# Block-diagonal content products, spread reciprocals, a narrower corner, and two expert steps exchanged

## The chip, the cores and the metric

One core of a Trainium2 chip runs the kernel. The core has a matrix engine (TensorE, PE in the profile, with its weight loads as PEld), a vector engine (VectorE, DVE), an activation engine (ScalarE, ACT), GpSimd (POOL), and SyncE (SP), which issues most DMA transfers. The engines have a queue each and wait for one another by semaphores. The metric is the time of one execution on the device, in microseconds (us).

## The reference

The input is an image of 16x16 positions with 192 channels, taken as 256 tokens. Three blocks follow one another, each with a residual addition:

```python
x = x + conv_attention(group_norm(x))   # 12 heads of 16; q, k, v by depthwise 3x3 convolutions and a layer norm;
                                        # softmax(q k / 4 + rel_h + rel_w) v, then + q, then a projection
t = tokens(x)
t = t + attention(layer_norm(t))        # 8 heads, keys of 16, values of 24 (below)
t = t + experts(layer_norm(t))          # 8 experts 192 -> 768 -> 192 with relu; the 2 likeliest of 8 weigh in per token

# attention: logits of one head
q = q / sqrt(16)
content  = (q + rel_content_bias) @ k.T
position = relative_shift((q + rel_pos_bias) @ pos_k.T)   # pos_k from step functions of the distance
out = softmax(content + position) @ v
```

## The kernel before

Everything stays in SBUF; all engines have an order written out by hand, and semaphores are counted by hand. Products that need accuracy split their operands into a high and a low part of type fp32r (`..._hi`, `..._lo`) and add the terms; others use fp32 operands, for which the trace shows two TensorE instructions per product, where fp32r shows one.

The first attention runs over 12 heads, in three groups (quads) of four. Per head: TensorE makes scores, GpSimd the positional bias, VectorE adds both and takes the maxima (L741), ScalarE exponentiates (L481), TensorE transposes (L1108), ScalarE and VectorE split the result (L488, L717), TensorE multiplies by the values (L1125). After each quad `reciprocal_sums` (L721) writes the reciprocals of 8 row sums, each repeated 16 times, in two instructions; TensorE transposes them (`sum_rows`), ScalarE copies them, VectorE multiplies the outputs by them (`finish_heads`), and TensorE projects (`project_out`).

The second attention works in 16 blocks of 16 queries; a block's score tile is 128 rows (8 heads x 16 queries) by 256 keys. `score1(s)` makes two blocks: `content(b)` is four products of 32 rows by 32 columns in the array, one per pair of heads, with weights `qblk` (query plus bias, or zero for the other head of the pair); `position(b)` multiplies features by a band of step functions, in fp32 for the first FB = 4 blocks and as high plus low part (L1242) for the twelve others; `corner(b)` corrects the first and the last block by one product whose constant operand has one column that is not zero. ScalarE builds `qblk` (L538) and the high features (`high_features`), GpSimd the low features of head pairs 0 to 2, VectorE those of pair 3 (`low_features(3)`). Then come maxima (L852), exponentials (L568), reciprocals (L856), scaling on GpSimd (L375), transposes (L1280), and their split. Values are made in `values_in` between score steps 2 and 3, and split in `high_values1` and `low_values1`.

In the experts, `up(e)` is three units of ten products (L1365), `down(e)` for each of two token tiles six pairs (L1389, L1390): one of 384 columns, against the high and the low part of the weights side by side, and one of 192. ScalarE and VectorE split the hidden units (L606, L906), VectorE adds the result, weighed by the router, in two additions per tile (L955). Weights of expert e+2 are loaded by SyncE, and split by ScalarE (L430), GpSimd (L356) and VectorE (L971). TensorE's order is up(0), up(1), down(0), transposes of the router's weights (L1399), up(2) with the bias sum (L1333) after its first unit, down(1), and then up(e), down(e-1). GpSimd begins with expert 2 once the router's weights are done (L393).

Of the kernel before, what the change touches and what calls it, by code (L numbers as in the profile page):

```python
# [9 lines left out]
TOK, CH = 256, 192  # L10
IMG = 16
TT = TOK // 128
# [40 lines left out]
def build(nc, xT_d, xtok_d, wqkv_d, cst0_d, cst1_d, cols_d, rows_d, relx_d, wp_d, w1cat_d, wout_d, gate_d,  # L53
# [5 lines left out]
    with ctx:  # L59
# [52 lines left out]
        one_of_head, odd_head = cst0[:, K_H1:K_H1 + 8], cst0[:, K_LOWROW:K_LOWROW + 1]  # L112
# [35 lines left out]
        rsum0 = sb("rsum0", 128, TT, HEADS0)  # L148
# [10 lines left out]
        rcbm = sb("rcbm", 128, 2)  # L159
# [4 lines left out]
        qblk = sb("qblk", 128, NB, 2, IB)  # L164
# [45 lines left out]
        def transpose_bank(s):  # L210
# [3 lines left out]
        UP_BANK = [4, 5, 6, 7]  # L214

# [11 lines left out]
            "rrep_done rrow_ps rrow_done oT_done proj_done x1_done "  # L227
            "ln_stats ln_aggr ln_log ln_rstd ln_xn rest_twice lxT_ps lxT_done lxTA_done "
            "q1_ps k1_ps v1_ps qblk_done qpos_done k1_done v1hi_done v1lo_done rf_ps rfeat_done rfhi_done rflo_done rfloD_done band_done rcor_ps rcor_done score1_done nmax1_done p1_done "
# [9 lines left out]
        def _(sp):  # L239
# [52 lines left out]
            for it in range(TT):  # L292
                sp.wait_ge(S["ysum_done"], 1 + 2 * TT * (EXPERTS - 1) + 2 * (it + 1))
                sp.dma_start(out_d[:, it, :], ysum[:, it, :]).then_inc(S["stored"], 16)
# [4 lines left out]
        def _(pool):  # L299
# [66 lines left out]
            for r in range(3):  # L366
                pool.wait_ge(S["rfhi_done"], r + 1)
# [31 lines left out]
        def _(act):  # L399
# [135 lines left out]
            act.wait_ge(S["rcbm_done"], 2)  # L535
            act.wait_ge(S["qpos_done"], 1)
            for a in range(2):
# [3 lines left out]
            def high_features(r):  # L541
                act.wait_ge(S["rfeat_done"], HEADS1 // 2 + r + 1)
# [19 lines left out]
            for s in range(NB // 2):  # L562
                if 3 <= s < NB // 2 - 1:
                    act.wait_ge(S["pT1_ps"], s - 2)
# [5 lines left out]
                if s == 2:  # L570
                    high_values1()
# [47 lines left out]
        def _(dve):  # L619
# [886 lines left out]
```

## Time and profile before

| | before |
|---|---|
| median of 3 runs | 167.42 us (167.25 to 167.98) |
| the profiled execution | 167.6 us, its span 165.8 us |
| TensorE busy | 155.5 us (94%) |
| weight loads busy | 126.6 us (76%) |
| VectorE busy | 114.6 us (69%) |
| ScalarE busy | 88.1 us (53%) |
| GpSimd busy | 85.4 us (52%) |
| mean granted TensorE clock | 0.996 |

The span runs from the first to the last instruction; what is left of the execution lies around it. Busy shares are averages over stages with different limits, and matmuls are pipelined, so a stage is read from the chain of waits: for each stretch of time it names the work that ended last.

### The profile page before, as it was taken

Reading aid. Unit: us, or ns where it says so; the run is one execution under the profiler, and the core shown is the slowest. Engines: PE = TensorE matmul, PEld = TensorE weight load, DVE = VectorE, ACT = ScalarE, POOL = GpSimd, SP = SyncE. Lnnn points to the kernel's source line nnn. Section 1 sums busy time; section 2 is a strip of 40 time slices with the busy share of each in tenths; the row PEclk is TensorE's granted clock in tenths of the full one; section 3 lists DMA queues with packets and bytes.
Section 4 is the critical chain, followed back from the end, with each engine's and each line's share of the span. In section 5 each row is a group of like instructions: output and inputs, shape, how many; then the busy total and the mean of one; then the engine's idle time right before and its main releaser. Section 6 shows DMA issues by size and latency. Waiting matters only on the chain.

```text
span 165.8 us, 3033 instructions
## 1 busy us (share of the span) xinstructions
PE 155.5 (94%) x1071; PEld 126.6 (76%) x1071; DVE 114.6 (69%) x284; ACT 88.1 (53%) x211; POOL 85.4 (52%) x112
## 2 busy tenths in 40 slices
PE   7699999999989978999999999997999999999992
PEld 5378476567767767446456997997999999999992
DVE  0638798689999864762766545385499697888752
ACT  3123527598696672564757625376256675663500
POOL 8499903697399206377637592008835538160000
PEclk9999999999999999999999999999999999999998
DMA  5960032215700000900000260036537838500001
GB/s 171 280 203 0 0 134 70 92 60 139 294 2 4 0 0 1 336 2 0 4 0 2 55 283 0 0 82 257 190 74 259 237 121 291 165 5 2 0 0 47
DMA packets 6548, 16.01 MB, mean 97 GB/s; under 512 B 1374, under 2 KB 3846, under 8 KB 6534
## 3 DMA queue, kind: packets, MB, share of 16 engines
q1 hardware_dynamic: 6246, 15.37, 28.9%
q10 hardware_dynamic: 288, 0.45, 0.9%
q8 instruction: 8, 0.13, 0.3%
q14 instruction: 6, 0.05, 0.1%
HBM read 14.81 MB, written 0.96 MB: 95 GB/s over the span
## 4 chain that ended last, share of the span: by engine, by line
PE 76%; DVE 8%; issue 4%; POOL 4%; DMA 3%; ACT 3%; ACTq 0%; DVEq 0%; POOLq 0%
PE bank L1365 18%; PE bank L1389 11%; PE bank L983 6%; PE bank L1229 5%; PE bank L1390 5%; PE bank L1019 5%; DMA cols<-in_cols 3%; PE bank L1242 3%; PE bank L1288 2%; DVE lnw L727 2%; DVE attn L741 2%; POOL tapw L309 2%; ACT p L481 2%; POOL attn L338 2%; PE bank L1009 2%
## 5 line engine op out<-in xcount | busy, mean ns | idle before, releaser
L356 POOL TENSOR_TENSOR wsplit<-wraw,wsplit 128x768 fp32r<-128x768 f32 (+3 forms) x20 | 34.6, 1748 | 36.7 <-ACT wsplit L430 15.8
L1365 PE MATMUL bank<-xparts,wsplit 128*128 128x256 f32 x240 | 31.0, 285 | 1.0 <-issue 0.9
L1365 PEld LDWEIGHTS bank<-xparts,wsplit 128*128 128x128 f32 x240 | 29.4, 191 | 1.7 <-ACT wsplit L430 1.2
L1389 PE MATMUL bank<-wsplit,parts 128*128 128x384 f32 x96 | 27.7, 358 | 0.0
L430 ACT ACTIVATE wsplit<-wraw 128x1536 fp32r<-128x1536 f32 (+1 forms) x16 | 21.1, 1324 | 9.9 <-PE bank L1390 8.0
L338 POOL TENSOR_TENSOR attn<-relt 128x256 f32<-128x256 f32 x24 | 18.5, 810 | 12.7 <-DMA relt<-rel_products 7.0
L1390 PE MATMUL bank<-wsplit,parts 128*128 128x192 f32 x96 | 24.0, 250 | 0.0
L606 ACT ACTIVATE parts<-bank 128x512 fp32r<-128x512 f32 x24 | 14.3, 597 | 13.6 <-PE bank L1365 13.4
L1390 PEld LDWEIGHTS bank<-wsplit,parts 128*128 128x128 f32 x96 | 18.3, 191 | 0.0
L1389 PEld LDWEIGHTS bank<-wsplit,parts 128*128 128x128 f32 x96 | 18.1, 188 | 0.0
L906 DVE SCALAR_TENSOR_TENSOR parts<-bank,parts 128x512 fp32r<-128x512 f32 x24 | 15.4, 680 | 3.6 <-ACT parts L606 3.6
L955 DVE SCALAR_TENSOR_TENSOR x<-bank,tokw,x 128x192 f32<-128x192 f32 x32 | 13.1, 416 | 6.2 <-PE bank L1390 5.5
L481 ACT ACTIVATE p<-attn,nmax 128x256 f32<-128x256 f32 x24 | 12.0, 503 | 4.6 <-DVE nmax L741 4.4
L971 DVE TENSOR_TENSOR wsplit<-wraw,wsplit 128x1152 fp32r<-128x1152 f32 x6 | 12.5, 2085 | 1.8 <-ACT wsplit L430 1.8
L983 PE MATMUL bank<-cst 128*128 128x256 f32 x50 | 13.2, 389 | 0.0
L656 DVE SCALAR_TENSOR_TENSOR acc<-pad,cols,acc 128x256 f32<-128x256 f32 (+1 forms) x24 | 11.2, 481 | 0.5
L1125 PE MATMUL bank<-parts 128*128 128x256 f32 x48 | 10.3, 319 | 1.2 <-DVE parts L717 0.5
L852 DVE TENSOR_REDUCE nmax<-bank 128x2 f32<-128x512 f32 (+1 forms) x9 | 5.7, 630 | 6.7 <-PE bank L1242 5.2
L741 DVE CUSTOM_DVE_ANT_0 attn<-bank,attn 128x256 f32<-128x256 f32 x24 | 9.0, 415 | 1.8 <-PE bank L1092 1.8
L375 POOL TENSOR_SCALAR p<-p,rrec 128x256 f32<-128x256 f32 x14 | 6.5, 478 | 6.7 <-DVE rrec L856 6.7
L1229 PE MATMUL bank<-ubuf,qblk 32*32 32x256 f32 x128 | 9.9, 385 | 0.0
L983 PEld LDWEIGHTS bank<-cst 128*128 128x128 f32 x50 | 8.6, 191 | 1.7 <-issue 0.7
(196 smaller groups left out, 281.0 us busy)
## 6 DMA issues: line engine op xcount, KB each, us to landing
wraw<-in_wexp SPq DMA_DIRECT2D x8, 768.0 KB, 4.6
wraw<-in_wexp SPq DMA_DIRECT2D x8, 576.0 KB, 4.5
cst<-in_cst SPq DMA_DIRECT2D x1, 544.0 KB, 7.5
rel_products<-ubuf SPq DMA_DIRECT2D x2, 248.0 KB, 2.2
wqkv<-in_wqkv SPq DMA_DIRECT2D x1, 432.0 KB, 5.5
wqkv<-in_wp SPq DMA_DIRECT2D x4, 96.0 KB
cst<-in_cst ACTq DMA_DIRECT2D x1, 376.5 KB, 4.3
w1cat<-in_w1cat SPq DMA_DIRECT2D x1, 336.0 KB, 6.8
```

The source lines that it names most:

```text
L338: pool.tensor_tensor(bias0[:, h % 2, it, :].rearrange("p (a b) -> p a b", a=IMG), rh, rw, ALU.add).then_inc(S["bias_done"], 1)
L356: pool.tensor_tensor(w[:, 1, a:b], wraw[0:p, e % 2, a:b], w[:, 0, a:b].bitcast(fp32), ALU.subtract).then_inc(S[done], 1)
L430: act.activation(wsplit[:, e % 2, 0, a:b], wraw[:, e % 2, a:b], ACT.Copy).then_inc(S[done], 1)
L481: act.activation(p0[:, h % 2, it, :], nscore[:, h % 2, it, :], ACT.Exp, scale=-1.0, bias=nmax0[:, h, it:it + 1], accum_out=rsum0[:, it, h: ...
L606: act.activation(h_hi[:, e % 2, 2 * j:2 * j + 2, :], halves(UP_BANK[u % 4], TOK), ACT.Relu).then_inc(S["hhi_done"], 1)
L906: dve.scalar_tensor_tensor(h_lo[:, e % 2, 2 * j:2 * j + 2, :], halves(UP_BANK[u % 4], TOK), 0.0, h_hi[:, e % 2, 2 * j:2 * j + 2, :].bitcas ...
L955: dve.scalar_tensor_tensor(ysum[:, it, :], bank[2 * (e % 2) + it][:, part * CH:(part + 1) * CH], tokw[:, it, e:e + 1], ysum[:, it, :], ALU ...
L983: mm(bank[b][:, 0:TOK], w, x, start=True, stop=True)
L1229: mm(score_place(b)[pair, :], qblk[pair, b, :, :].rearrange("p a i -> p (a i)"), k1T[pair, :], start=True, stop=False)
L1365: last = mm(halves(UP_BANK[u % 4], TOK)[:, i, :], wt, x[:, :], start=(n == 0), stop=(n == len(terms) - 1))
L1389: mm(y, h_hi[:, e % 2, hh, t], w[:, :, c], start=(hh == 0), stop=False)
L1390: last = mm(y[:, 0, :], h_lo[:, e % 2, hh, t], w[:, 0, c], start=False, stop=(hh == HT - 1))
```

## The change

- `reciprocal_sums`: one reciprocal of the 8 sums, then two copies that repeat each 16 times.
- `content(b)` for blocks 4 to 15: one product of 128 rows with block-diagonal weights `qblk` (all 8 heads). Blocks 0 to 3 keep the four products, from `qtile`. ScalarE makes two `qtile` pieces of 64 elements and eight `qblk` pieces of 192; GpSimd makes their bias.
- The features of head pair 3 come first; `low_features(3)` stands ahead of the first maxima.
- `values_in` moves into `score1(2)`, behind content(4); `high_values1` moves ahead of the exponentials of step 2.
- `corner(b)`: only the 16 columns around the one that is not zero.
- Router transposes and bias sum get banks 6 and 7; down(1) and the bias sum come ahead of up(2); VectorE splits all hidden units of expert 1 before the router copy.
- The last expert's second token tile adds all three terms in the same 192 columns, and one addition takes the place of two.

```diff
-        rcbm = sb("rcbm", 128, 2)
+        rcbm = sb("rcbm", 128, 2 + HEADS1)
-        qblk = sb("qblk", 128, NB, 2, IB)
+        qtile = sb("qtile", 128, FB, 2, IB)
+        qblk = sb("qblk", 128, NB - FB, HEADS1, IB)
+        ROUTE_BANK, BIAS_BANK = 6, 7
...
+            pool.tensor_scalar(rcbm[:, 2:], one_of_head, cols[:, C_RCB:C_RCB + 1], 1.0,
+                               ALU.mult, ALU.mult).then_inc(S["rcbm_done"], 1)
...
             for r in range(3):
-                pool.wait_ge(S["rfhi_done"], r + 1)
+                pool.wait_ge(S["rfhi_done"], r + 2)
...
-            act.wait_ge(S["rcbm_done"], 2)
+            act.wait_ge(S["rcbm_done"], 3)
             act.wait_ge(S["qpos_done"], 1)
             for a in range(2):
-                act.activation(qblk[:, :, a, :], bank[1][:, 0:TOK].rearrange("p (b i) -> p b i", i=IB), ACT.Identity,
-                               scale=quarter_of_parity[:, a:a + 1], bias=rcbm[:, a:a + 1]).then_inc(S["qblk_done"], 1)
+                act.activation(qtile[:, :, a, :], queries[:, 0:FB, :], ACT.Identity,
+                               scale=quarter_of_parity[:, a:a + 1], bias=rcbm[:, a:a + 1]).then_inc(S["qtile_done"], 1)
+            for h in range(HEADS1):
+                act.activation(qblk[:, :, h, :], queries[:, FB:NB, :], ACT.Identity,
+                               scale=quarter_of_head[:, h:h + 1], bias=rcbm[:, 2 + h:3 + h]).then_inc(S["qblk_done"], 1)
-            for r in range(HEADS1 // 2):
-                high_features(r)
+            for n, r in enumerate((3, 0, 1, 2)):
+                high_features(n, r)
...
             for s in range(NB // 2):
+                if s == 2:
+                    high_values1()
...
-                if s == 2:
-                    high_values1()
...
+                dve.reciprocal(rrec0[:, :, heads], rsum0[:, :, heads]).then_inc(S["rrec_done"], 1)
                 if g:
                     dve.wait_ge(S["rrow_ps"], g)
+                dve.wait_ge(S["rrec_done"], g + 1)
                 for half in range(2):
-                    dve.reciprocal(rrep[:, :, 64 * half:64 * (half + 1)].rearrange("p t (h d) -> p t h d", h=4),
-                                   rsum0[:, :, heads].unsqueeze(3).broadcast_to([128, TT, 4, HD0])).then_inc(S["rrep_done"], 1)
+                    dve.tensor_copy(rrep[:, :, 64 * half:64 * (half + 1)].rearrange("p t (h d) -> p t h d", h=4),
+                                    rrec0[:, :, heads].unsqueeze(3).broadcast_to([128, TT, 4, HD0])).then_inc(S["rrep_done"], 1)
...
-            for r in range(HEADS1 // 2):
+            for r in (3, 0, 1, 2):
                 masked_features(r, FB, NB)
+            low_features(3)
...
-                if s == 0:
-                    low_features(3)
...
-                    for part in range(2):
+                    one_part = e == EXPERTS - 1 and it == TT - 1
+                    for part in range(1 if one_part else 2):
...
-                split_hidden(e, units[:2])
+                split_hidden(e, units)
                 if e == 1:
                     dve.wait_ge(S["tokwT_ps"], 1)
-                    dve.tensor_copy(tokwT[:, :], bank[3][0:EXPERTS, 0:TOK]).then_inc(S["tokwT_done"], 1)
-                split_hidden(e, units[2:])
-                if e == 1:
+                    dve.tensor_copy(tokwT[:, :], bank[ROUTE_BANK][0:EXPERTS, 0:TOK]).then_inc(S["tokwT_done"], 1)
...
+                if b >= FB:
+                    mm(score_place(b), qblk[:, b - FB, :, :].rearrange("p h i -> p (h i)"), k1T[:, :], start=True, stop=False)
+                else:
+                    for r in range(HEADS1 // 2):
...
+                keys = slice(TOK - IB, TOK) if i == 0 else slice(0, IB)
+                return mm(score_place(b)[:, keys], rcorner[:, i, :, :].rearrange("p h i -> p (h i)"),
+                          cst1[0:IB, K_CORNER + i * TOK + keys.start:K_CORNER + i * TOK + keys.stop], start=False, stop=(b > 0))
...
                 if s == 2:
                     pe.wait_ge(S["rfeat_done"], HEADS1)
+                    pe.wait_ge(S["qblk_done"], HEADS1)
...
                 if 2 * s == FB:
+                    values_in()
                     pe.wait_ge(S["rflo_done"], 3)
...
             for s in range(3):
                 score1(s)
-            values_in()
...
                 pe.wait_ge(S["tokwT_done"], 1)
+                pe.wait_ge(S["hlo_done"], 4)
...
+                    if u == HT + 1:
+                        pe.wait_ge(S["ysum_done"], 1)
...
-                    if u == HT:
-                        bias_sum()
...
-                if e == 1:
-                    pe.wait_ge(S["ysum_done"], 1)
...
+                        if e == EXPERTS - 1 and it == TT - 1:
+                            mm(y[:, 0, :], h_hi[:, e % 2, hh, t], w[:, 0, c], start=(hh == 0), stop=False)
+                            mm(y[:, 0, :], h_hi[:, e % 2, hh, t], w[:, 1, c], start=False, stop=False)
+                            last = mm(y[:, 0, :], h_lo[:, e % 2, hh, t], w[:, 0, c], start=False, stop=(hh == HT - 1))
+                            continue
...
+            down(1)
+            bias_sum()
             up(2)
-            down(1)
```

## Rows read from the trace of the kernel before

**Rows 1.** Chain of waits, first attention: start us, us, what ended last

```profile
52.29 0.36 DVE attn L741
...
56.71 1.77 DVE lnw L727 x2
...
58.52 0.44 PE bank L1135 x2
```

**Rows 2.** Chain of waits, second attention

```profile
73.06 0.56 PE bank L1229 x8
...
73.62 0.44 PE bank L1242 x2
...
75.06 1.30 PE bank L1223 x8
...
88.08 0.64 PE bank L1234 x2
```

**Rows 3.** Chain of waits, experts 1 to 3

```profile
115.21 0.90 issue
...
116.10 1.43 PE bank L1365 x10
...
124.36 3.61 PE bank L1365 x30
```

**Rows 4.** Windows: stretch, us, each engine's busy us, clock, DMA

```profile
114.00:118.00 4.00, 3.10 (x23) 2.71 (x22) 1.01 (x2) 2.62 (x3) 4.00 (x4) 1.00 0.37 93
...
164.00:165.80 1.80, 0.00 (x0) 0.00 (x0) 0.00 (x0) 0.00 (x0) 0.00 (x0) 0.67 0.17 55
```

**Rows 5.** Groups by shape: line, engine, operation, shapes, count, busy us, mean ns

```profile
L727 DVE RECIPROCAL lnw<-rsum 128x128 f32<-128x128 f32 x6 | 5.3, 916 | 0.0
...
L856 DVE RECIPROCAL rrec<-rsum 128x2 f32<-128x2 f32 x7 | 1.1, 154 | 0.0
...
L928 DVE TENSOR_TENSOR ubuf<-prob 128x64 f32<-128x64 f32 x2 | 0.4, 222 | 0.0
...
L670 DVE TENSOR_SCALAR lnw<-lnw,kscale 64x256 f32<-64x256 f32 x1 | 0.8, 782 | 0.0
...
L554 ACT ACTIVATE xparts<-bank 128x192 fp32r<-128x192 f32 x2 | 0.5, 330 | 0.0
```

**Rows 6.** Timeline, first attention: start us, us, engine, line, operation

```profile
45.85 5.87 POOL L338 TENSOR_TENSOR attn<-relt 128x256 f32<-128x256 f32 x8 [2.51 <-DVE nmax L741]
...
51.46 0.28 PE L1092 MATMUL bank<-wsplit,xparts 32*128 32x256 f32 x2
...
57.19 0.81 PE L1149 MATMUL bank<-wqkv,lnw 128*128 128x192 f32 x4
```

**Rows 7.** Waits, second attention: who <- for whom: us, times, longest

```profile
PEld bank L1242 <- issue: 4.9, 12, 0.4
```

**Rows 8.** Chain of waits, full fp32 products of 256 columns, and products of 8

```profile
98.97 2.16 PE bank L983 x10
...
104.34 1.07 PE bank L1342 x8
```

**Rows 9.** Timeline, start of the second attention

```profile
66.48 1.02 ACT L538 ACTIVATE qblk<-bank,rcbm,quarter_of_parity 128x256 f32<-128x256 f32 x2 [1.86 <-DVE ubuf L809]
...
69.99 2.90 POOL L369 TENSOR_TENSOR wsplit<-tapw,wsplit 128x384 fp32r<-128x384 f32 x3 [2.79 <-ACT wsplit L543]
```

**Rows 10.** Timeline, experts: GpSimd's and ScalarE's split of weights

```profile
112.38 7.21 POOL L356 TENSOR_TENSOR wsplit<-wraw,wsplit 128x768 fp32r<-128x768 f32 x4 [11.99 <-DVE tokw L944]
...
129.00 1.49 ACT L430 ACTIVATE wsplit<-wraw 128x1536 fp32r<-128x1536 f32 x1 [0.39 <-DMA wraw<-in_wexp]
```

**Rows 11.** Chain of waits, products of down and the last addition

```profile
111.86 0.20 PE bank L1389
...
112.06 0.09 PE bank L1390
...
163.29 0.42 DVE x L955
```

More of the change, by code:

```diff
@@ L226, in build @@
             "vT_done vhi_done vlo_done u_ps u_act u_dve rel_out0 rel_out1 rel_out2 rel_out3 rel_in0 rel_in1 bias_done score_done nscore_done p_done pT_ps pThi_done pT_done o_done "
-            "rrep_done rrow_ps rrow_done oT_done proj_done x1_done "
+            "rrec_done rrep_done rrow_ps rrow_done oT_done proj_done x1_done "
             "ln_stats ln_aggr ln_log ln_rstd ln_xn rest_twice lxT_ps lxT_done lxTA_done "
-            "q1_ps k1_ps v1_ps qblk_done qpos_done k1_done v1hi_done v1lo_done rf_ps rfeat_done rfhi_done rflo_done rfloD_done band_done rcor_ps rcor_done score1_done nmax1_done p1_done "
+            "q1_ps k1_ps v1_ps qtile_done qblk_done qpos_done k1_done v1hi_done v1lo_done rf_ps rfeat_done rfhi_done rflo_done rfloD_done band_done rcor_ps rcor_done score1_done nmax1_done p1_done "
             "rrec1_done pn1_done pn1_last pT1_ps pT1hi_done pT1_done o1_ps o1T_done o1TA_done out1_ps x2_done "
@@ L958, in _ @@
             for e in range(1, EXPERTS):
-                split_hidden(e, units[:2])
+                split_hidden(e, units)
                 if e == 1:
                     dve.wait_ge(S["tokwT_ps"], 1)
-                    dve.tensor_copy(tokwT[:, :], bank[3][0:EXPERTS, 0:TOK]).then_inc(S["tokwT_done"], 1)
-                split_hidden(e, units[2:])
-                if e == 1:
+                    dve.tensor_copy(tokwT[:, :], bank[ROUTE_BANK][0:EXPERTS, 0:TOK]).then_inc(S["tokwT_done"], 1)
                     dve.wait_ge(S["b2_ps"], 1)
-                    dve.tensor_tensor(ysum[:, :, :], bank[2][:, 0:TT * CH].rearrange("p (t c) -> p t c", t=TT), x2[:, :, :], ALU.add).then_inc(S["ysum_done"], 1)
+                    dve.tensor_tensor(ysum[:, :, :], bank[BIAS_BANK][:, 0:TT * CH].rearrange("p (t c) -> p t c", t=TT), x2[:, :, :], ALU.add).then_inc(S["ysum_done"], 1)
                 add_expert(e - 1)
@@ L1226, in content @@
             def content(b):
-                for r in range(HEADS1 // 2):
-                    pair = slice(32 * r, 32 * (r + 1))
-                    mm(score_place(b)[pair, :], qblk[pair, b, :, :].rearrange("p a i -> p (a i)"), k1T[pair, :], start=True, stop=False)
+                if b >= FB:
+                    mm(score_place(b), qblk[:, b - FB, :, :].rearrange("p h i -> p (h i)"), k1T[:, :], start=True, stop=False)
+                else:
+                    for r in range(HEADS1 // 2):
+                        pair = slice(32 * r, 32 * (r + 1))
+                        mm(score_place(b)[pair, :], qtile[pair, b, :, :].rearrange("p a i -> p (a i)"), k1T[pair, :], start=True, stop=False)
             def corner(b):
@@ L1233, in corner @@
                 pe.wait_ge(S["rcor_done"], 1)
-                return mm(score_place(b), rcorner[:, i, :, :].rearrange("p h i -> p (h i)"), cst1[0:IB, K_CORNER + i * TOK:K_CORNER + (i + 1) * TOK],
-                          start=False, stop=(b > 0))
+                keys = slice(TOK - IB, TOK) if i == 0 else slice(0, IB)
+                return mm(score_place(b)[:, keys], rcorner[:, i, :, :].rearrange("p h i -> p (h i)"),
+                          cst1[0:IB, K_CORNER + i * TOK + keys.start:K_CORNER + i * TOK + keys.stop], start=False, stop=(b > 0))
             def position(b):
@@ L1246, in score1 @@
                 if s == 0:
-                    pe.wait_ge(S["qblk_done"], 2)
+                    pe.wait_ge(S["qtile_done"], 2)
                     pe.wait_ge(S["k1_done"], 1)
@@ L1331, in bias_sum @@
                 pe.wait_ge(S["tokwT_done"], 1)
+                pe.wait_ge(S["hlo_done"], 4)
                 for it in range(TT):
-                    last = mm(bank[2][:, it * CH:(it + 1) * CH], tokwT[:, it * 128:(it + 1) * 128], b2[:, :], start=True, stop=True)
+                    last = mm(bank[BIAS_BANK][:, it * CH:(it + 1) * CH], tokwT[:, it * 128:(it + 1) * 128], b2[:, :], start=True, stop=True)
                 last.then_inc(S["b2_ps"], 1)
@@ L1398, in _ @@
             for it in range(TT):
-                last = tr(bank[3][0:EXPERTS, it * 128:(it + 1) * 128], tokw[:, it, :], ident)
+                last = tr(bank[ROUTE_BANK][0:EXPERTS, it * 128:(it + 1) * 128], tokw[:, it, :], ident)
             last.then_inc(S["tokwT_ps"], 1)
+            down(1)
+            bias_sum()
             up(2)
-            down(1)
             for e in range(3, EXPERTS):
```

13 lines of the change are left out of this document (7 added, 6 removed).

## The prediction

> **What bounds the kernel now.** I read the windows first, for stages in which TensorE stands still; then the chain of waits, which names for each stretch the engine that ends last; then the groups by shape, for prices; last the timeline, for what would be late next. The reader is to see three stages. In the first attention (30 to 61 us) the chain changes hands among VectorE, GpSimd, ScalarE and TensorE, and the reciprocals of L727 lie on it at each of their three places; the last pair lies there whole, 1.77 us, with TensorE's transposes behind it [rows 1]. In the second attention (66 to 89 us) the chain is TensorE alone: per block of 16 queries a content product (L1229), then position products (L1242) [rows 2]. In the experts it is TensorE too, with one hole of 0.90 us [rows 3]: only 3.10 us of the 4 from 114 to 118 are busy [rows 4].
>
> The sum is made against the profiled execution, 167.6 us (span 165.8 and 1.8 around it); the median of the three timed runs is 167.42, 0.2 below it.
>
> **Small reciprocals (L727).** Three times two reciprocals of 128 elements, 0.916 each [rows 5], become one of 8 elements, a wait for it, and two copies that spread it. The nearest small reciprocal takes 0.154 [rows 5]; with the semaphore I put 0.2. The copies are not in the trace. Low end: two operations of 64 elements at 0.222 [rows 5] less overlap, 0.4 for the pair. High end: an SBUF-to-SBUF operation of VectorE with GpSimd at work, 0.782 [rows 5], 1.6 for the pair. I take 0.4, nearer in size, so VectorE wins 1.77 - 0.6 = 1.2 at each place; at the high end it wins nothing. What is late next cuts it. Group 2: the chain waits 1.77 for it, but TensorE's project_out(1) runs until 57.19 + 0.81 = 58.0 [rows 6], so sum_rows starts at 58.0 where it started at 58.52 [rows 1]: 0.5. Group 1: the next VectorE work on the chain began at 52.29 [rows 1] and could begin 1.1 earlier, but the scores of head 10, which it needs, end at 51.46 + 0.28 = 51.74 [rows 6]: 0.5. GpSimd adds biases throughout that time (45.85 to 51.7 [rows 6]), so the high end of the copies may apply just here. Group 0 has scores and the key parts of quad 2 right behind it: 0.25. Sum 1.25; ends 0.5 (group 2 alone) and 1.6 (what waits behind moves along).
>
> The Trainium skill (VectorE: DVE Perf Modes, section "The perf-mode tier table (the rule you actually need)") states that an fp32 copy within SBUF runs at two elements a cycle, and its page SBUF — State Buffer (Terms, "shared port pair") that VectorE and GpSimd then exclude one another for a whole instruction. The 0.782 beside GpSimd [rows 5] agrees with the second; by it groups 0 and 1 would win little, and the third, with GpSimd idle, all.
>
> **Full content products.** A block costs 0.56 for four 32x32 products and 0.44 for the position products [rows 2]. TensorE also shows twelve waits, 4.9 us together, of the weight load behind them [rows 7]: it does not start while the small products run. A full fp32 product of 256 columns costs 2.16 / 5 = 0.43 back to back [rows 8]. So 0.13 per block, for twelve blocks 1.56. Ends: 0 (small and full alike) and 1.7.
>
> The Trainium skill (TensorE: Matmul & The Clock Gate, "Measured speedup vs the span model") has four small products side by side cost one product plus some 4 ns each; by that a block would win some 0.02. The page TensorEngine Tiling (Array Packing), "Key Properties", has a change of tile mode drain the array; the row of 0.56 against 0.43 sides with the drain.
>
> The price is paid on ScalarE. Two activations of 256 elements took 1.02 [rows 9]; now two of 64 and eight of 192 stand there, and behind them in its queue the high features, on which VectorE's low features, all maxima after them, GpSimd's low features and TensorE's position(4) wait. One of 192 without scale and bias operands takes 0.33 [rows 5], half of the 1.02 is 0.51; I take 0.42, between. Then 66.48 + 0.7 + 8 x 0.42 = 70.5; high features of pair 3 at 71.0; VectorE's low_features(3), as large as one of GpSimd's pieces at 2.90 / 3 = 0.97 [rows 9], until 72.0, and now ahead of maxima(0). Nobody on the chain sees that: the exponentials of step 0 are wanted at score1(3), at 76. GpSimd's three pieces run from 71.4 to 74.3. TensorE does content(4) at 73.06 [rows 2], 0.43, then values_in, 1.30 [rows 2], which moved here: position(4) at 74.8. Cover 0.5. At 0.33 the cover is 1.2; at 0.51 GpSimd ends at 75.4 and TensorE waits 0.6 to 0.7. The new wait on qblk_done (70.5 against 73.06) costs nothing, with all of TensorE's queue behind it. values_in still fills 1.30 once. high_values1, ahead of the exponentials of step 2 on ScalarE, waits for values that are ready at 75.0, and step 2 has no scores before 74.8 + 3 x 0.43 = 76.1: nothing.
>
> **Corner of 16 columns.** corner(0) ends before the masked features that position(0) waits for: nothing. corner(15), 0.64 on the chain [rows 2], ends the scores: two passes of 256 columns, 0.43, become two of 16. Passes of 8 columns took 1.07 / 8 = 0.13 [rows 8], so 0.27 or less: I take 0.2; ends 0.1 and 0.36.
>
> **down(1) ahead of up(2).** The hole of 0.90 stands before up(2) [rows 3], which waits for GpSimd's low parts of expert 2's weights: begun at 112.38, four in 7.21, so two until 116.0 [rows 10]. down(1) needs none of that: its weights' parts stand ahead of those in GpSimd's queue, and its last hidden part, which stood behind the wait for the router's transposes on VectorE, now stands ahead of it. So down(1), 12 pairs at 0.29 [rows 11], fills 115.2 to 118.6, the bias sum follows, and up(2) finds its weights ready for some 3 us. Gain 0.90, and up(2)'s slow start: ten of its products took 1.43 [rows 3], where 30 take 3.61 [rows 3], so 0.2. Sum 1.1; ends 0 and 1.15. What moves with it: up(2) ends 3.4 - 1.1 = 2.3 us later, and with it SyncE's bias rows for expert 4 and, behind them in its queue, the load of expert 5, whose split began at 129.00 behind its DMA [rows 10]; at 130, plus 1.5 and GpSimd's 3.6, it is whole at 135.1, and up(5) is due at 124.36 + 2 x (3.61 + 3.42) - 1.1 = 137.3. Covered by 2 us. VectorE's bias addition to ysum, wanted by up(2)'s second unit, begins as the bias sum ends; even twice the 0.42 of an addition of half its size [rows 11] fits into the first unit's 3.61 / 3 = 1.2: covered. down(1)'s earlier end frees ScalarE's and VectorE's work on expert 3 sooner.
>
> **One addition at the end.** The last VectorE addition, 0.42 [rows 11], with its wait goes: 0.43, whole on the chain. The price: six products of 384 columns at 0.20 become twelve of 192. One of 192 takes 0.09 between neighbours [rows 11]; the weight load may not follow so fast, as passes of 8 columns took 0.13 [rows 8]. Between 0 and 6 x 3 x 0.13 - 6 x 0.285 = 0.7 more; I take 0.10 a product, 0.1 more. Gain 0.3; ends -0.27 and 0.43.
>
> **Sum.** 1.25 + 1.56 + 0.2 + 1.1 + 0.3 = 4.4, so 167.6 - 4.4 = 163.2 (163.0 against the median).
>
> **Rivals.** (1) The small products ran side by side and the full ones win nothing: 163.2 + 1.5 = 164.7. For it: their four streams overlap. Against: 0.56 beside 0.43. (2) ScalarE is late: at 0.51 a piece position(4) becomes the new wait, 0.7: 163.9. (3) The copies are slowed by GpSimd, and only group 2 wins: 163.2 + 0.75 = 163.95. For it: the row of 0.782; against: the reciprocals leave room. (4) The hole moves: down(1) meets a late hidden part or weight part, and no 1.1 is won: 164.3. Against: nothing in its queue order is later than 115. (5) Slower than before: TensorE's clock. After the last product the granted clock is at a mean of 0.67 from 164.0 to the end [rows 4], so it falls to the lower of 1.2 and 2.4 GHz once TensorE stands still. If the late low features made TensorE wait long enough at position(4) for that, every us of its work would take two; over the next five steps (2 x 0.86 + 0.44 = 2.16 each) this adds 10.8: 174.0. It is slower than before if the low clock lasts over 4.4 us of work. The hole of 0.90 left the clock at 1.00 [rows 4], so it decides only from a wait over that, with the low features later than 75.7; even my high end gives 75.5.
>
> **How the numbers follow.** Forecast 0.55; rivals (1) 0.10, (2) 0.12, (3) 0.12, (4) 0.07, (5) 0.04. All gains at their ends would give 162.4; the range runs from 162.2 to 165.0, which takes in (1) to (4) singly. 0.5% (0.84 us) is about what a measurement of this kernel can tell from no change; for that three rivals would have to meet: 0.05. Faster 0.91, slower 0.04.
>
> **What would show it.** Full content products 0.43 apart from their position products, without the weight-load waits; corner(15) near 0.45; position(4) without a wait behind values_in; no hole between 114 and 118; L727's successors under 0.8 together; one VectorE addition after the last product. I am wrong if ScalarE's eight products take over 0.5 each, if the spreading copies take over 0.4 each, or if down(1) waits.

## The result and the profile after

The changed kernel takes 162.16 us (median of 4 runs, 161.94 to 162.35) beside 167.45 us (167.25 to 167.98); the ratio is 0.9669, 95% interval [0.9635, 0.9704]. It is faster by 5.3 us; the forecast was 163.2 us (163.0 against the median), and the measured time lies 0.04 us under the low end of its range. Its profiled execution took 162.1 us, its span 160.3 us (165.8 before). In some executions of each kernel the granted clock sinks for a short stretch, which makes them 1 to 3 us longer; below, a ratio, which leaves the longest of them out, goes before a median, and prices are taken from stretches whose clock stood at 1.00.

Starts of the same piece of work in the two traces, in us from the start of the span, cut the gain into stages (the first four from the timeline, the others from the chain of waits):

| from | before | after | won in this stage |
|---|---|---|---|
| start to the convolution's products | 20.25 | 20.09 | 0.16 |
| to VectorE's last output product of the first attention (L733, then L743) | 59.60 | 59.77 | -0.33 |
| to the feature products (L1213, then L1220) | 66.84 | 67.01 | 0.00 |
| to the value products of the second attention (L1288, then L1301) | 92.17 | 87.82 | 4.52 |
| to down(2) | 127.97 | 122.49 | 1.13 |
| to the end of the last addition | 163.71 | 158.26 | -0.03 |
| to the end of the span | 165.8 | 160.3 | 0.05 |

So the first attention lost, the second won 2.5 times what was forecast, and the experts with the last addition won 1.1 us of the 1.4 forecast. Chain of waits of the changed kernel, first attention (start us, us, what ended last), the answer to [rows 1]:

```profile
49.82 1.50 POOL attn L342 x2
51.32 2.36 DVE lnw L737
...
53.72 0.44 PE bank L1142 x2
```

The second copy of group 1 lies on the chain with 2.36 us, and TensorE's `sum_rows` waits behind it. What stands beside it shows in the timeline of VectorE and GpSimd (start us, us, engine, line, operation):

```profile
50.55 3.12 DVE L737 COPY lnw<-rrec 128x128 f32<-128x128 f32 x2
...
52.28 1.39 DVE L751 CUSTOM_DVE_ANT_0 attn<-bank,attn 128x256 f32<-128x256 f32 x1
...
58.04 0.36 DVE L737 COPY lnw<-rrec 128x128 f32<-128x128 f32 x2
...
45.17 6.14 POOL L342 TENSOR_TENSOR attn<-relt 128x256 f32<-128x256 f32 x8 [1.95 <-DVE nmax L751]
51.26 1.02 POOL L348 TENSOR_TENSOR xb<-xtok,rows 128x384 f32<-128x384 f32 x1
52.20 1.39 POOL L351 MEMSET xparts<- 128x1536 f32 x1
```

The same kernel, the durations of the copies' line (ns: least, median, most; then first and last start):

```profile
L737 DVE COPY lnw<-rrec x6: 220/514/2357, 42.4 to 58.2; 128x128 f32<-128x128 f32 x6
```

One pair of copies takes 0.36 us with GpSimd idle (group 2), one 0.94 us beside two of its additions (group 0), and one 3.12 us beside its work at 51 to 53 us (group 1). The first of the slow pair ends as GpSimd's additions do (51.3), the second as its memset does (53.6). VectorE's next instruction (L751) is recorded from 52.28 on, as GpSimd's addition ends, and ends with the copy; the trace leaves open whether the copy stood still during the memset or was only late to end.

From the start of one group's reciprocals to the next (50.62 and 56.71 us before, 50.26 and 57.74 after), and from the stage's two ends, group 0 won 0.20 us, group 1 lost 1.39 and group 2 won 0.86. Forecast were 0.25, 0.5 and 0.5.

Chain of the second attention: the first corner, the moved values, and a block of step 2, the answer to [rows 2]:

```profile
69.15 0.32 PE bank L1245 x2
...
73.35 1.30 PE bank L1230 x8
74.66 0.27 PE bank L1253 x2
74.92 0.43 PE bank L1235 x2
75.36 0.24 PE bank L1253 x2
```

Timeline of the same stretch: ScalarE's pieces, GpSimd's low features, the last corner, the answer to [rows 9]:

```profile
67.24 3.33 ACT L546 ACTIVATE qblk<-bank,rcbm,cst 128x192 f32<-128x192 f32 x8
...
71.47 2.90 POOL L373 TENSOR_TENSOR wsplit<-tapw,wsplit 128x384 fp32r<-128x384 f32 x3 [3.98 <-ACT wsplit L551]
...
83.97 0.39 PE L1245 MATMUL bank<-cst,ubuf 16*128 16x16 f32 x2
```

The content went from 0.56 to 0.43 us as forecast, but the position products went from 0.44 to 0.24 us too. The change does not touch them. Their weight loads, which waited twelve times before [rows 7], show no wait now. ScalarE's pieces took 3.33 / 8 = 0.42 us, GpSimd's low features ended at 74.37 us, and TensorE did its first position product (L1253) at 74.66 us without a wait.

Windows of the experts (TensorE's busy us first, then weight loads, VectorE, ScalarE, GpSimd, granted clock), the answer to [rows 4]:

```profile
114.00:118.00 4.00, 4.00 (x30) 3.61 (x30) 2.63 (x6) 0.87 (x2) 1.25 (x1) 1.00 0.29 119
```

Chain of the experts, for [rows 3], and at its end the last products and the addition, for [rows 11]:

```profile
114.27 0.84 PE bank L1346 x4
115.11 7.38 PE bank L1380 x60
...
125.89 3.79 PE bank L1380 x30
...
157.58 0.11 PE bank L1402
157.69 0.13 PE bank L1403
...
157.84 0.42 DVE x L964
```

The hole is gone: up(2) and up(3) follow down(1) and the bias sum in one stretch of 60 products. But up(4) now takes 3.79 us, where every later one takes 3.61 as before. Timeline of GpSimd's split of expert 4's weights, and of up(4)'s weight loads:

```profile
120.98 4.78 POOL L360 TENSOR_TENSOR wsplit<-wraw,wsplit 128x768 fp32r<-128x768 f32 x2 [5.72 <-ACT wsplit L434]
...
125.82 3.64 PEld L1380 LDWEIGHTS bank<-xparts,wsplit 128*128 128x128 f32 x30 [0.17 <-issue]
```

GpSimd ends at 125.76, and the first weight load, which waits for that split by a semaphore, begins at 125.82: up(4) starts 0.18 us late. GpSimd's split follows ScalarE's, which stands in ScalarE's queue behind up(2)'s hidden units; with down(1) no longer between up(2) and up(4), there is less time for both. GpSimd's two pieces also took 4.78 us, where before they took 3.63, with VectorE's own subtraction in SBUF (L978) at work between 122.04 and 124.05.

### The profile page after: what moved, and what is told of

It is laid out like the page before. It is cut to its first block, busy times and chain, and to the rows that moved or that the text cites. A ratio compares the mean times of both kernels' runs of the same rounds, so it can differ in the third digit from the quotient of the medians.

```text
span 160.3 us, 2907 instructions
## 1 busy us (share of the span) xinstructions
PE 151.3 (94%) x1005; PEld 129.1 (81%) x1005; DVE 109.9 (69%) x286; ACT 90.1 (56%) x219; POOL 89.1 (56%) x113
## 4 chain that ended last, share of the span: by engine, by line
PE 79%; POOL 6%; ACT 5%; DVE 4%; DMA 3%; issue 1%; ACTq 0%; POOLq 0%
PE bank L1380 18%; PE bank L1405 11%; PE bank L990 5%; PE bank L1026 5%; PE bank L1406 5%; POOL attn L342 4%; DMA cols<-in_cols 3%; PE bank L1235 3%; PE bank L1301 2%; POOL tapw L311 2%; PE bank L1016 2%; PE bank L1132 2%; PE bank L1308 2%; PE bank L1099 2%; PE bank L1011 2%; ACT parts L568 2%
## 5 line engine op out<-in xcount | busy, mean ns | idle before, releaser
L360 POOL TENSOR_TENSOR wsplit<-wraw,wsplit 128x768 fp32r<-128x768 f32 (+3 forms) x20 | 38.0, 1921 | 32.2 <-DVE tokw L953 12.0
L1405 PE MATMUL bank<-wsplit,parts 128*128 128x384 f32 x90 | 26.1, 359 | 0.0
L1406 PE MATMUL bank<-wsplit,parts 128*128 128x192 f32 x90 | 22.5, 250 | 0.0
L1406 PEld LDWEIGHTS bank<-wsplit,parts 128*128 128x128 f32 x90 | 17.2, 191 | 0.0
L964 DVE SCALAR_TENSOR_TENSOR x<-bank,tokw,x 128x192 f32<-128x192 f32 x31 | 12.6, 415 | 6.5 <-PE bank L1406 4.6
L1405 PEld LDWEIGHTS bank<-wsplit,parts 128*128 128x128 f32 x90 | 16.9, 188 | 0.0
L978 DVE TENSOR_TENSOR wsplit<-wraw,wsplit 128x1152 fp32r<-128x1152 f32 x6 | 10.9, 1820 | 1.6 <-ACT wsplit L434 1.6
L751 DVE CUSTOM_DVE_ANT_0 attn<-bank,attn 128x256 f32<-128x256 f32 x24 | 9.6, 485 | 2.1 <-PE bank L1099 2.1
L725 DVE TENSOR_TENSOR parts<-bank,parts 128x512 fp32r<-128x512 f32 x12 | 8.3, 688 | 2.0 <-ACT parts L492 1.9
L1132 PEld LDWEIGHTS bank<-parts 128*128 128x128 f32 x48 | 6.7, 189 | 2.7 <-DVE parts L725 1.8
L311 POOL TENSOR_SCALAR tapw<-cst,cols 128x128 f32<-128x128 f32 x18 | 7.6, 441 | 2.0 <-DMA cols<-in_cols 2.0
```

The lines of the kernel that those rows point to most:

```text
L360: pool.tensor_tensor(w[:, 1, a:b], wraw[0:p, e % 2, a:b], w[:, 0, a:b].bitcast(fp32), ALU.subtract).then_inc(S[done], 1)
L964: dve.scalar_tensor_tensor(ysum[:, it, :], bank[2 * (e % 2) + it][:, part * CH:(part + 1) * CH], tokw[:, it, e:e + 1], ysum[:, it, :], ALU ...
L1132: last = mm(bank[O0_BANK[g]][:, 0:TOK], values_of(jt, h), pT0[:, h % 2, part, jt, :], start=(h % 4 == part == jt == 0), stop=(h % 4 == 3 a ...
L1405: mm(y, h_hi[:, e % 2, hh, t], w[:, :, c], start=(hh == 0), stop=False)
L1406: last = mm(y[:, 0, :], h_lo[:, e % 2, hh, t], w[:, 0, c], start=False, stop=(hh == HT - 1))
```

## The experiments

Each kernel was compared with the kernel before on the same chip. Two questions had to be told apart: why the copies lost what the small reciprocals should have won, and where the second attention found 4.5 us in place of 1.76 (content and corner).

**The large reciprocals back.**

```diff
-                dve.reciprocal(rrec0[:, :, heads], rsum0[:, :, heads]).then_inc(S["rrec_done"], 1)
...
-                    dve.tensor_copy(rrep[...], rrec0[...].broadcast_to(...))
+                    dve.reciprocal(rrep[...], rsum0[...].broadcast_to(...))
```

> The changed kernel with the two large reciprocals of every group of heads back in place of the small one and its two copies. Theory (the copies beside GpSimd's work are the loss): in the changed kernel the two copies of group 1 took 3.12 us, the second of them 2.36 us although the shortest copy of this form took 0.22 us, and the first attention ended 0.17 us later than before where 1.25 us less was forecast. The old reciprocals stood beside the same work of GpSimd and took about 0.9 us each. So this kernel is 0.3 us faster than the changed one: about 161.9 us, ratio to before 0.967 or below. Rival (the copies do win their 1.25 us and the loss has another cause, such as the shifted start): it is 1.25 us slower than the changed kernel, about 163.4 us.

Measured: 162.18 us (161.68 to 163.34), ratio 0.9673 [0.9632, 0.9714]. The rival's 163.4 is out; 0.3 us is below what the interval resolves. The stretch from the convolution to the last output product is 59.92 - 20.57 = 39.35 us, to the hundredth that of before (59.60 - 20.25), and 0.33 us below the changed kernel's 59.77 - 20.09 = 39.68. The durations of the six reciprocals (ns: least, median, most):

```profile
L735 DVE RECIPROCAL lnw<-rsum x6: 885/914/944, 42.6 to 57.9; 128x128 f32<-128x128 f32 x6
```

Timeline, the pair beside GpSimd:

```profile
50.95 1.75 DVE L735 RECIPROCAL lnw<-rsum 128x128 f32<-128x128 f32 x2
```

The same output, the same GpSimd beside it: a reciprocal takes 0.89 to 0.94 us with and without it. So GpSimd's work does not slow every VectorE instruction.

**GpSimd held back.**

```diff
+            pool.wait_ge(S["rrep_done"], 4)
             pool.wait_ge(ld["xtok"], 16)
```

> The changed kernel; GpSimd waits for the copies of group 1 (count 4 of their semaphore) ahead of its addition to the tokens and its memset. Theory (the copies are held up by GpSimd's work on the other side of the same memory): the second copy of group 1 falls from 2.36 us to about 0.3 us, the end of the first attention comes 1.3 to 1.6 us earlier, and the time is about 160.7 us. Rival (the copies are long of themselves, or for a wait that the trace puts down to them): the copy stays at 2 us or more, and the time is 162.2 us or more, as GpSimd's work now comes later.

Measured: 160.65 us (160.36 to 160.79), ratio 0.9563 [0.9528, 0.9599], an interval wholly below that of the change. Timeline of VectorE and GpSimd:

```profile
50.65 0.98 DVE L738 COPY lnw<-rrec 128x128 f32<-128x128 f32 x2
...
45.26 6.15 POOL L342 TENSOR_TENSOR attn<-relt 128x256 f32<-128x256 f32 x8 [1.95 <-DVE nmax L752]
51.71 1.01 POOL L349 TENSOR_TENSOR xb<-xtok,rows 128x384 f32<-128x384 f32 x1 [0.30 <-DVE lnw L738]
```

The first copy still ends with GpSimd's additions, at 51.4; the second now takes what it needs. The stretch is 58.05 - 20.19 = 37.86 us: 1.49 us below before. That is what the small reciprocals are worth when group 1's second copy runs free, between the forecast's 1.25 and its high end of 1.6; group 1's first copy (0.85 us) and group 0's second (0.80) still waited for GpSimd's additions.

**ScalarE spreads groups 0 and 1.**

```diff
+                if h in (5, 9):
+                    spread(h // 4 - 1)      # act.activation(rrep[...], rrec0[...].broadcast_to(...), ACT.Copy)
```

> The changed kernel; ScalarE instead of VectorE spreads the small reciprocals of groups 0 and 1 (four copies of 128x128), VectorE only those of group 2. Theory (VectorE's copies are held up by GpSimd, ScalarE's are not): the four copies take 0.3 to 0.4 us each on ScalarE, the chain no longer runs through VectorE at 51 us, and the time is 160.5 to 160.9 us. Rival (ScalarE has no room there, as its exponentials feed the products): the exponentials of the third group come 0.7 us later and the time is 162 to 163 us.

Measured: 161.24 us (160.43 to 163.44), ratio 0.9593 [0.9550, 0.9636]. Timeline of ScalarE:

```profile
52.43 0.49 ACT L503 ACTIVATE lnw<-rrec 128x128 f32<-128x128 f32 x2
```

Two copies in 0.49 us while GpSimd added, and the stretch is 59.37 - 21.54 = 37.83 us, as with GpSimd held. The median is 0.3 us above the expected range; the ratio gives 6.8 us against the kernel before, within the interval of the run with GpSimd held (6.7 to 7.9), and the stretch decides for the theory.

**A maximum in place of the copy.**

```diff
-                    dve.tensor_copy(rrep[...], spread)
+                    dve.tensor_tensor(rrep[...], spread, spread, ALU.max)
```

> The changed kernel; VectorE spreads the small reciprocals not with a copy but with a maximum of the value with itself (tensor_tensor, the same 128x128 elements, the same places, the same work of GpSimd beside it). The large reciprocals, which stand in the same place, were not held up by GpSimd. Theory A (it is the form of the copy that GpSimd's work shuts out): each maximum takes 0.2 to 0.5 us beside GpSimd, the 2.36 us are gone, and the time is 160.5 to 161.0 us, as with GpSimd held back. Theory B (any short instruction between two places of SBUF is shut out while GpSimd works there): they take as long as the copies and the time is 162.2 us.

Measured: 161.39 us (161.19 to 161.56), ratio 0.9614 [0.9575, 0.9652]: between the two theories. Timeline:

```profile
50.80 1.92 DVE L738 TENSOR_TENSOR lnw<-rrec 128x128 f32<-128x128 f32 x2
...
57.39 0.49 DVE L738 TENSOR_TENSOR lnw<-rrec 128x128 f32<-128x128 f32 x2
...
51.51 1.06 POOL L348 TENSOR_TENSOR xb<-xtok,rows 128x384 f32<-128x384 f32 x1
52.51 1.38 POOL L351 MEMSET xparts<- 128x1536 f32 x1
```

The pair takes 0.49 us alone and 1.92 beside GpSimd. Its second half ends at 52.7, behind GpSimd's addition but 1.2 us before the memset does; the copy had to wait for the memset too. So both forms wait for whole GpSimd instructions, the copy for more kinds of them, and the reciprocal for none.

The Trainium skill (SBUF — State Buffer, "SBUF: two separate sides") states this as a rule: the ports that VectorE and GpSimd share are an exclusive lock for a whole instruction, wanted by a VectorE operation in a two-port mode, or by one with two SBUF inputs against a GpSimd operation that reads SBUF. All three forms here agree with it (the copy up to 2.36 us beside GpSimd, the maximum up to 1.09, the reciprocal 0.89 to 0.94); that the memset blocks one form and not the other was read from these ends and not tried by itself.

**The content of all blocks small again.**

```diff
-                if b >= FB:
-                    mm(score_place(b), qblk[:, b - FB, :, :].rearrange("p h i -> p (h i)"), k1T[:, :], start=True, stop=False)
-                else:
+                if True:
```

> The changed kernel with the content of all sixteen blocks in 32x32 products, as before, and ScalarE's two copies of the queries instead of ten; the order of the high and low features, the place of the second values' products and the corner stay changed. Theory (both passages cost, 0.32 us a block by the traces): twelve blocks lose 3.9 us, about 166.0 us. The prediction's price (0.13 us a block): 1.6 us, about 163.7 us. Rival (the gain in the second attention came from the moved values' products and features): 162.2 us.

Measured: 166.38 us (166.04 to 167.67), ratio 0.9919 [0.9886, 0.9951]: 4.2 us above the changed kernel. From the feature products to the value products it takes 93.36 - 68.64 = 24.72 us, where the changed kernel takes 20.81: 3.91, or 0.33 a block. One block of its chain:

```profile
80.29 0.56 PE bank L1234 x8
80.85 0.43 PE bank L1248 x2
```

The position products, which this kernel issues just as the changed one, are back at 0.43. What is left against before, (92.17 - 66.84) - 24.72 = 0.61 us, is the two corners; the moved values and features win nothing by themselves.

**Before, with neighbouring contents side by side.** In the kernel before, the even block's position products go first, so that the two contents of a step touch; the start and stop flags follow.

```diff
-                if s != 1:
+                if s == 0:
                     content(2 * s)
...
                 last = position(2 * s)
+                if 2 * s >= FB:
+                    last = content(2 * s)
```

> The kernel before; in blocks 4 to 15 the even block's position products now stand ahead of its content products, so that the 32x32 content products of two neighbouring blocks stand side by side: per pair of blocks the engine goes from full products to 32x32 products and back once instead of twice. No product is added or taken away. Theory (both passages cost, into the small products and out of them: 0.13 us beside the content as forecast, and about 0.20 us beside the position products, which fell from 0.44 to 0.24 us when no small product stood ahead of them): six passages both ways fall away at 0.32 us, 1.9 us in all, about 165.5 us. The prediction's price (0.13 us a block, the position products unchanged at 0.44 us): 0.8 us, about 166.6 us. Rival (the small products are slow of themselves, whatever stands around them): no difference, 167.4 us.

Measured: 166.57 us (166.14 to 170.31), ratio 0.9933 [0.9904, 0.9963], some 1.1 us faster (0.6 to 1.6 by the interval): less than 1.9, and not apart from 0.8; the trace tells them apart. A step of its chain:

```profile
79.41 1.00 PE bank L1229 x16
80.41 0.43 PE bank L1244 x2
80.84 0.44 PE bank L1285 x4
81.28 0.24 PE bank L1244 x2
```

Timeline of TensorE, the start of block 4, with the idle time ahead of it and what ended that:

```profile
75.96 0.47 PE L1244 MATMUL bank<-wsplit 128*128 128x256 f32 x2 [0.51 <-DVE wsplit L827]
```

A pair of blocks takes 1.00 + 0.43 + 0.24 = 1.67 us instead of 2.00, with the same products. The position products that follow another full product take 0.24, those behind small ones 0.43, where the prediction's price kept both at 0.44. What the total lacks stands in the last row: moved ahead of its content, block 4's position product waits for VectorE's low features.

**The same from block 6 on.**

```diff
-                if 2 * s >= FB:
+                if 2 * s > FB:
                     last = content(2 * s)
```

> The kernel before with the content products of neighbouring blocks side by side again, but from block 6 on only; blocks 4 and 5 keep their order. With all six pairs joined 1.1 us were won where the price of both passages gave 1.9 us; in that trace each pair from block 6 on was 0.325 us shorter (2.11 in place of 2.435 us), but the position products of block 4, now ahead of their content, waited 0.57 us for VectorE's low features. Theory (that wait took the rest): five pairs at 0.325 us without it, 1.6 us, about 165.9 us. Rival (the joined products delay what follows them, whatever stands at block 4): 166.4 to 166.6 us.

Measured: 166.47 us (165.81 to 169.01), ratio 0.9906 [0.9869, 0.9944]. From the feature products to the value products 91.84 - 68.15 = 23.69 us, where before took 92.17 - 66.84 = 25.33: 1.64 us, five pairs at 0.33. The ratio gives 1.6 us as well (0.9 to 2.2, which takes in the rival's 1.0 to 1.2); by the stretch the theory stands.

**down(1) ahead of up(2), alone on the kernel before.** VectorE's steps and the two banks change with it, as in the diff.

```diff
+            down(1)
+            bias_sum()
             up(2)
-            down(1)
```

> The kernel before with one part of the change alone: down(1) and the sum of the biases ahead of up(2), with the two banks and VectorE's steps that go with it. The prediction's 1.1 us (the 0.90 us and the 0.2 us of a chain that waited for GpSimd's and ScalarE's parts of up(2)'s weights): about 166.4 us. In the two traces the stretch from the routing's transposes to down(2) became 1.13 us shorter, so the same. Rival (the stretch in the changed kernel became shorter because everything ahead of it ended 4.4 us earlier, and the weights then were as late as before): 167.4 us, or later, if the hole now lies ahead of up(2)'s second half.

Measured: 166.47 us (166.28 to 169.63), ratio 0.9933 [0.9887, 0.9980]. Its chain:

```profile
115.48 0.22 PE bank L1396 x2
...
119.11 0.84 PE bank L1332 x4
119.96 7.38 PE bank L1366 x60
```

From the routing's transposes to down(2) it takes 119.96 + 7.38 - 115.48 = 11.86 us instead of 127.97 - 114.99 = 12.98: 1.12 us, as in the changed kernel. The exchange does not need the earlier start. Here too up(4) takes 3.79 us, so 0.18 us of it is given back.

**The two additions back, and the wide corner.**

```diff
-                    for part in range(1 if one_part else 2):
+                    for part in range(2):
```

```diff
-                keys = slice(TOK - IB, TOK) if i == 0 else slice(0, IB)
+                keys = slice(0, TOK)
```

> The changed kernel with the last token tile's products of 384 columns and its two additions back. The prediction gave the one addition 0.3 us: 162.5 us. By the two traces the end won 0.15 us (the third product of 192 columns of each step takes back half of it): 162.3 us. Rival (nothing to be won, as the products in their three parts take what the addition gives): 162.15 us.

> The changed kernel with corner products of 256 columns. The prediction gave 0.2 us, all of it at the last block, as the first block's corner ends before the features that follow it: 162.35 us. By the traces each of the two corners became 0.3 us shorter (0.62 to 0.32 us and 0.64 to 0.33 us), and if both lie on the path it is 0.6 us: 162.75 us. If only the last does, 162.45 us. Rival (neither): 162.15 us.

Measured: two additions 162.56 us (162.10 to 163.60), ratio 0.9712 [0.9674, 0.9750], which alone separates neither value from the other. In the traces the end of the last addition lies 158.38 - 155.80 = 2.58 us behind the start of the previous tile's additions, where the changed kernel has 158.26 - 155.83 = 2.43: 0.15 us. The wide corner: 163.19 us (162.90 to 163.79), ratio 0.9742 [0.9711, 0.9773], 1.0 us above the change, more than the 0.6 expected. Its chain, the two corners:

```profile
69.17 0.62 PE bank L1245 x2
...
84.32 0.64 PE bank L1245 x2
```

Timeline of its GpSimd and VectorE behind the last corner:

```profile
85.88 0.48 POOL L379 TENSOR_SCALAR attn<-attn,rrec 128x256 f32<-128x256 f32 x1
...
86.24 1.24 DVE L888 TENSOR_SCALAR attn<-attn,rrec 128x256 f32<-128x256 f32 x1
...
86.33 1.00 POOL L385 TENSOR_TENSOR xb<-x,rows 128x384 f32<-128x384 f32 x1
```

The same timeline of the changed kernel:

```profile
85.60 0.48 POOL L379 TENSOR_SCALAR attn<-attn,rrec 128x256 f32<-128x256 f32 x1
...
85.81 0.41 DVE L888 TENSOR_SCALAR attn<-attn,rrec 128x256 f32<-128x256 f32 x1
...
86.04 1.04 POOL L385 TENSOR_TENSOR xb<-x,rows 128x384 f32<-128x384 f32 x1
```

Each corner is 0.3 us longer, and both lie on the path. From the feature products to the value products it takes 88.72 - 67.03 = 21.69 us beside 20.81, so in the traces 0.3 us are left. They go with one turn: in both kernels VectorE's scaling (L888) begins while GpSimd's own scaling (L379) is at work. In the changed kernel it ends before GpSimd's addition (L385) has got far, after 0.41 us; here the addition comes first, and the scaling ends behind it, after 1.24 us, with TensorE's last transposes waiting 0.47 us. No run sets this turn by itself.

**A better version, in two steps.** With GpSimd held back, blocks 0 to 3 are put together (contents 0 and 2, positions 0 and 2, contents 1 and 3, positions 1 and 3); then VectorE takes a second low part from GpSimd.

```diff
+            position(0)
+            position(2)
+            content(1)
+            content(3)
...
-            for r in range(3):
+            for r in range(1, 3):
...
+            low_features(0, 2)
```

> The changed kernel with GpSimd held back until the copies of group 1 are done (160.65 us by itself), and the first four blocks, whose content stays in 32x32 products, put together: the content of blocks 1 and 3 stands side by side, as that of blocks 0 and 2 does, and the position products follow, so that one passage into and one out of the small products fall away. By the price of both passages that is 0.32 us: about 160.3 us. Rival (the first block's scores now end 0.7 us later, and VectorE's maxima and ScalarE's exponentials, which follow it, are what the later products wait for): 160.7 to 161.3 us.

> The kernel with GpSimd held back and the first blocks joined, and one thing more: VectorE makes two of the four low parts of the features, GpSimd two. In the trace of that kernel the first position products of block 4 waited from 73.7 to 74.0 us for GpSimd's three low parts (2.90 us), so the 0.3 us that the joining wins was given back there. Theory (that wait is what is late): it goes, and the time is 160.1 us, 0.3 us below the 160.4 us of that kernel. Rival (VectorE's second low part delays its maxima, and they hold ScalarE's exponentials and the products of block 6): 160.4 us or more.

Measured: 160.40 us (160.11 to 161.69), ratio 0.9566 [0.9522, 0.9610], and 160.15 us (159.80 to 161.25), ratio 0.9562 [0.9528, 0.9596]. Chain of the first, about block 4's position products (L1254):

```profile
71.06 2.90 POOL wsplit L374 x3
...
74.00 0.50 PE bank L1254 x2
```

Timeline of GpSimd in the second, its two low parts:

```profile
69.81 1.98 POOL L374 TENSOR_TENSOR wsplit<-tapw,wsplit 128x384 fp32r<-128x384 f32 x2 [4.38 <-ACT wsplit L552]
```

Chain of the second, at the same place (L1255):

```profile
70.95 1.30 PE bank L1232 x8
72.26 0.24 PE bank L1255 x2
```

In the first, the wait for GpSimd is on the chain: the prediction's second rival, which the changed kernel escaped by 0.3 us. In the second it is gone. The second's interval lies below that of the change: it beats both kernels, by 7.3 and about 1.8 to 2.0 us. The steps from 160.65 to 160.40 to 160.15 are each smaller than the intervals, and only the traces carry them.

## Why the prediction was wrong

| step | forecast | measured | where |
|---|---|---|---|
| small reciprocals | 1.25 | -0.33 | stretch, large ones back |
| full content products | 1.56 | 3.9 | small content back |
| corner | 0.2 | 0.6 | traces, wide corner |
| down(1) ahead of up(2) | 1.1 | 1.12 | that part alone |
| one addition at the end | 0.3 | 0.15 | two traces |
| up(4) late | 0 | -0.18 | chain |
| sum | 4.4 | 5.3 | span won 5.5, 0.2 of it outside these stages |

Two large misses of opposite sign left a total only 1 us off. That it came so near was luck, and the total alone would have hidden both.

**Full content: the term was mis-sized.** The prediction compared the content's 0.56 with a full product's 0.43 and kept the position pair at 0.44, as a price of its own. That 0.44 held the way back from 32x32 to full products. [rows 3] already had the price without it: 30 products of the same shape and type as L1242 in 3.61 us, 0.12 each, so 0.24 a pair. By that row a block would have won 0.13 + 0.20 = 0.33 us, and the term would have been 4.0. The Trainium skill (TensorEngine Tiling (Array Packing), "Key Properties") says that a change of tiling mode drains TensorE. The prediction counted that passage once per block; the traces show a cost in both directions, about 0.12 us into the small products (1.00 for two blocks instead of 1.12) and 0.20 us out of them, with weight loads that wait behind the small products (twelve times, [rows 7]) and ahead of them (L1229, nine times, 2.2 us); they do not tell the drain from the late weight loads. The four small products did run side by side, as the first rival had it: beside its neighbour a second block's content costs 1.00 - 0.56 = 0.44 us, as much as a full product. What the full content saves is the passages.

**Small reciprocals: the copies' price.** The prediction took 0.4 us a pair, "nearer in size"; that holds for group 2 alone (0.36). Beside GpSimd, its high end of 1.6 us a pair was meant as the worst case, and it was 3.12. Its own sign of being wrong, copies over 0.4 us each, came. The rival on this (copies slowed by GpSimd, only group 2 wins) named the mechanism and mis-sized it: group 1 did not merely win nothing but lost more than group 2 won. The high end came from one instruction beside GpSimd (0.782 us), as though a wait could last no more than one GpSimd instruction; the second copy did not end before two in a row had ended. The chance of 0.12 was too low as well, since [rows 6] showed GpSimd at work until 51.7 us, through the first 1.1 of the 1.8 us of group 1's reciprocals.

**Corner: cover that was not there.** corner(0) was put at nothing because position(0) would wait for masked features. Those features are ready first: in the changed kernel VectorE ends those of the first four blocks at 69.06 us, and the corner ends at 69.47. TensorE goes from the corner into the position products in both traces, and both corners won 0.3 us.

**The exchange of up(2) and down(1)** went as forecast in price and mechanism (1.12 us). Its cover had a gap: the prediction followed the weights of expert 5 and not those of expert 4, and up(4) starts 0.18 us late. **The last addition**: the price of the narrow products was 0.11 us where 0.10 was taken, three to a step, and half the gain went there. (By its own figures the low end of this term is -0.2 and not -0.27, as 6 x 3 x 0.13 - 6 x 0.285 is 0.63.) **ScalarE's pieces** took 0.42 us as forecast, and position(4) did not wait; but the cover was 0.3 us, not 0.5, as GpSimd's parts ended at 74.37 and TensorE came at 74.66. No stretch of the chain turned to the lower clock for want of work, so the slower rival had no occasion.

The low end of the range joined all single gains at their ends (162.4) and went 0.2 below. It failed because the end of the content term (1.7) was no bound: it assumed that the neighbour's price would stay.

## What to carry to other kernels

Where small array products stand between full ones, price the whole alternation and not the small product alone: look elsewhere in the same trace for the neighbour's shape and type without the change of mode, and take the difference on both sides. For VectorE beside GpSimd, compare the form of the instruction and not its size: a copy and a scaling within SBUF waited for whole GpSimd instructions, two in a row in one case, while a reciprocal four times as long did not; order GpSimd's uncritical work behind such a copy, or give the copy to ScalarE. After moving a step, follow every later step whose inputs it sets free, the next one in line first. And an interval that two forecasts share can still be settled by one stretch of the trace.

## What the runs showed that was not expected

- A copy of 0.22 us took 2.36 us beside GpSimd. It did not end at the joint of GpSimd's addition and memset, although it had been waiting since before the addition ended, and VectorE's next instruction was recorded from that joint on.
- The same VectorE scaling (L888), begun in both kernels during the same GpSimd instruction, took 0.41 us in one and 1.24 us in the other, by whether it or GpSimd's next instruction came first. A price read from one trace holds for that order only.
- Position products take 0.24 us behind full products and 0.43 to 0.44 us behind 32x32 products, with identical instructions.
- Joining the small products on the kernel before, with no product added or removed, wins 0.33 us per pair of blocks.
